# ScalarE's tanh of the preceding cell stands one gate later in the first step of an LSTM segment

## Chip, core and metric

The program runs on one core of one Trainium2 chip. The metric is the device time of one execution in microseconds (us); lower is better. Three engines matter here: TensorE (PE in the profile; PEld is its weight load), which multiplies matrices into PSUM; ScalarE (ACT), which applies sigmoid and tanh and reads PSUM; VectorE (DVE), which multiplies, adds and copies elementwise. GpSimd (POOL) and the DMA queues play no part in what the change touches. The engines run their own instruction streams and wait for each other by semaphores.

## What is computed

A graph layer pair, then windowed LSTMs over time, a layer norm, a graph attention and a second layer norm. The change lies in the LSTMs:

```python
def step(carry, x_t):
    h, c = carry
    g = x_t @ Wih.T + h @ Whh.T + bias
    i, f, gg, o = jnp.split(g, 4, axis=-1)
    c = jax.nn.sigmoid(f) * c + jax.nn.sigmoid(i) * jnp.tanh(gg)
    h = jax.nn.sigmoid(o) * jnp.tanh(c)
    return ((h, c), None)
...
for p in range(1, MAX_SKIP + 1):
    nw = Tv // p
    wins = h[:, :nw * p, :].reshape(Bv * nw, p, Hd)
    last = _lstm_last(Wih[p - 1], Whh[p - 1], bih[p - 1], bhh[p - 1], wins)
    idx = jnp.arange(nw) * p + (p - 1)
    h = h.at[:, idx, :].set(last.reshape(Bv, nw, Hd))
```

Here Bv is 32, Tv 256 and Hd 128. For p = 1 to 4, windows of p time steps run through an LSTM from a zero state, and the last state of each window replaces a row of h. In the first step of a window (s = 0) there is no h and no c, so the forget gate drops out and c is the product of input gate and candidate gate.

## The kernel before

**Steps.** The LSTM stage runs from about 89 to 358 us. Its work is cut into 33 steps, numbered n = 0 to 32 in the hand-written table ORDER: (p, job, s), where a job is a group of up to 32 windows and s the time step in them. The table begins (1,0,0), (1,1,0), (1,2,0), (1,3,0), (2,0,0), (1,4,0), (2,0,1), (2,1,0), (1,5,0), (2,1,1), (2,2,0), (1,6,0), (2,2,1), (3,0,0), (1,7,0), (3,0,1), (2,3,0). 17 of the 33 steps have s = 0 (a start step, the first LSTM step of a segment): n = 0 to 5, 7, 8, 10, 11, 13, 14, 16, 18, 21, 24, 27. Steps of different jobs alternate, so that one's chain runs beside another's matmuls.

**TensorE.** A step multiplies the state by four gates' weights (three at s = 0). State and weights are split in a high and a low part, and each gate adds up hi*hi, hi*lo and lo*hi, in two halves of up to 512 columns: six matmuls per gate from x, and six more from the recurrent h where s > 0. Each gate has two PSUM banks of its own and no second buffer, so the first matmul of gate g in step n+1 waits (gate_sb of g) until ScalarE has read gate g of step n. Gates are numbered I = 0 (input), G = 1 (candidate), F = 2 (forget), O = 3 (output). For p = 1 a gate is finished before the next begins (IN_TURN); for p > 1 the order is I hi, G hi, I lo, G lo, F, O (PASSES), and then the same from h. Its first matmul of a step also waits (h_high) for the high part of the step that wrote the rows of h that it reads, and the first low matmul (h_split) for the low part. For step 4, (2,0,0), that is step 1; step 6 needs the recurrent h of step 4, step 9 of step 7, step 12 of 10, step 15 of 13. In step 9 the forget gate also waits (graph_dve) for a small calculation of VectorE on the adjacency, adj_edge at L738, since both use the same PSUM banks.

**ScalarE.** One activation per gate (L563) and one tanh of the cell per step (L542, tanh_cell). Where step n+1 is not a start step, tanh_cell(n) follows gate O of step n. Where step n+1 is a start step, it is delayed into that step's gates: the change is about this place. tanh_cell(m) waits for c_ready of step m, the instruction of VectorE that wrote the cell. For p = 1 the cell lies in the tile of gate G itself (cell_of), with two buffers by the step's parity; so the G activation of step n overwrites what tanh_cell(n-2) reads.

**VectorE.** Its order is written out at L829 to L845. In step n: new_state(n-1) (o * tanh, L808, which waits for the tanh of step n-1, and the copy to the high part, L811 or L814), then new_cell(n) (L773, or L775, L777, L782 at s > 0) and low_state(n-1) (L823 or L826). If steps n-1 and n are both start steps new_cell(n) comes ahead of low_state(n-1), else behind it. Then set_up(n): pieces of the later stage, at n = 1 (L721 to L728), 8 (L736 to L738), 13 and 16.

In names of the rows below, gate, tanh_c, cell, h_rec_hi and h_rec_lo stand for several buffers; hT_hi and hT_lo are the two parts of h over time.

Of the kernel before, what the change touches and what calls it, by code (L numbers as in the profile page):

```python
# [23 lines left out]
GATE_I, GATE_G, GATE_F, GATE_O = range(4)  # L24
# [44 lines left out]
def build(nc, x, adjT, adj, layers, WihT, WhhT, bih, bhh, linear, heads, src, ends, out):  # L69
# [164 lines left out]
    def sem(name):  # L234
        return stacks["all"].enter_context(nc.semaphore(name))
# [16 lines left out]
    in_gate, keep_gate, c_ready, tanh_ready = (sem(s) for s in ("in_gate", "keep_gate", "c_ready", "tanh_ready"))  # L252
# [13 lines left out]
    def ge(eng, s, value):  # L266

        if isinstance(value, int) and value <= 0:
            return
        eng.wait_ge(s, value)  # L270
# [27 lines left out]
    def flat(t, nw):  # L298
        return t[:, :, 0:nw * HB]

    def starts_at(n):

        return n < NS and STEPS[n]["s"] == 0
# [187 lines left out]
    def _(act):  # L491
# [39 lines left out]
        def tanh_cell(m):  # L531

            st, par = STEPS[m], m % 2
            if m == NS - 1:

                for h in range(2):
                    act.wait_ge(c_ready, m + 1 + h)
                    nc.scalar.activation(flat(tanh_c[par], st["nw"])[:, h], flat(cell_of(st, par), st["nw"])[:, h],
                                         ACT.Tanh).then_inc(tanh_ready, 1)
                return  # L540
            act.wait_ge(c_ready, m + 1)
            nc.scalar.activation(flat(tanh_c[par], st["nw"]), flat(cell_of(st, par), st["nw"]), ACT.Tanh).then_inc(tanh_ready, 1)  # L542

        act.wait_ge(bias_ready, 1)
        for n, st in enumerate(STEPS):
            p, s, nw, par = st["p"], st["s"], st["nw"], n % 2
            for g in range(4):
                if g == GATE_F and s == 0:
                    continue

                act.wait_ge(gate_ps[g], (st["full"] if g == GATE_F else n) + 1)

                if g == GATE_O and n > 1:
                    ge(act, h_split, STEPS[n - 2]["kept"])
                    if STEPS[n - 2]["final"]:
                        act.wait_ge(last_h, 1)
                elif g != GATE_O:
                    ge(act, c_ready, n - 1)
                if g == GATE_O and n < 2:

                    act.wait_ge(graph_dve, GRAPH_ORDER)
                r = GATE_ROW[g]
                nc.scalar.activation(flat(gate[g][par], nw), ps[:, 2 * g:2 * g + 2, 0:nw * HB], GATE_FUNC[g],  # L563
                                     bias=bias_gate[:, p - 1, r:r + 1]).then_inc(gate_sb[g], 1)

                if g == GATE_I and n > 0 and s == 0:
                    tanh_cell(n - 1)
            if not starts_at(n + 1):
                tanh_cell(n)
# [710 lines left out]
```

## Time and profile before

| | |
|---|---|
| median of 3 runs | 509.7 us (509.64 to 511.19) |
| the profiled execution | 510.39 us, its span 508.5 us |
| busy in the span: PE, DVE, ACT | 461.4 us (91%), 374.4 us (74%), 311.2 us (61%) |
| granted TensorE clock, mean of the span | 0.962 |
| LSTM stage, 89 to 358 us: PE busy | 254.78 of 269.00 us |

The page lists busy time by engine, a line of tenths over 40 slices, the chain that ended last and the costliest groups of instructions with the idle time before them and who ended it. The trace behind it can be asked for a timeline of a stretch, for waits by engine and for busy time and granted clock by stretch. Ends of matmuls are modelled, so starts of matmuls are compared here.

### The profile page before, as it was taken

How to read it: one execution, taken by the hardware profiler on the slowest of the kernel's cores; microseconds unless marked ns; L12 is line 12 of the kernel's file. 1: busy time of each engine (PE TensorE's matmuls, PEld its weight loads, DVE VectorE, ACT ScalarE, POOL GpSimd, SP SyncE). 2: the span in 40 equal slices, each digit the busy share in tenths (PEclk: the TensorE clock that was granted, in tenths of full speed). 3: DMA queues.
4: the chain of work that ended last, by engine and by line, in shares of the span. 5: the costliest groups of instructions: out<-in, count | busy, mean ns of one | idle time of the engine just before them, and what ended most of it. 6: DMA issues, size and time to landing. Idle time of an engine off the chain costs nothing. (4 is left out here: it accounts for less than half of the span.)

```text
span 508.5 us, 7465 instructions
## 1 busy us (share of the span) xinstructions
PE 461.4 (91%) x2418; PEld 388.1 (76%) x2418; DVE 374.4 (74%) x767; ACT 311.2 (61%) x446; POOL 98.2 (19%) x105
## 2 busy tenths in 40 slices
PE   5999996989979899999999999998379999988992
PEld 5999895767857677778798878876268888977992
DVE  2777776399584867867667776546799999688886
ACT  4767655477646475464646445554768786624897
POOL 3454565000000000000000113201132232123330
PEclk9999999798999999999999999999579999989996
DMA  6612210000000000000000000000112120000223
GB/s 191 213 54 62 55 49 1 1 0 0 1 0 0 1 1 1 0 2 0 0 1 0 2 1 1 0 1 1 62 63 59 46 62 0 2 2 0 97 95 139
DMA packets 8522, 16.09 MB, mean 32 GB/s; under 512 B 1456, under 2 KB 1840, under 8 KB 8240
## 3 DMA queue, kind: packets, MB, share of 16 engines
q1 hardware_dynamic: 8496, 15.75, 9.6%
q8 instruction: 15, 0.25, 0.2%
q14 instruction: 11, 0.09, 0.1%
HBM read 11.56 MB, written 4.19 MB: 31 GB/s over the span
## 5 line engine op out<-in xcount | busy, mean ns | idle before, releaser
L563 ACT ACTIVATE gate<-ps,bias_gate 128x1024 f32<-128x1024 f32 (+1 forms) x115 | 119.4, 1085 | 79.6 <-PE ps L1003 78.9
L1003 PE MATMUL ps<-hT_hi,wl_hi 128*128 128x512 f32 (+1 forms) x230 | 75.1, 409 | 11.0 <-ACT gate L563 6.7
L1003 PE MATMUL ps<-hT_hi,wl_lo 128*128 128x512 f32 (+1 forms) x230 | 73.6, 402 | 0.0
L1003 PE MATMUL ps<-hT_lo,wl_hi 128*128 128x512 f32 (+1 forms) x230 | 69.9, 404 | 0.0
L452 POOL TENSOR_TENSOR h_whole<-hT_hi,hT_lo 128x1024 f32<-128x1024 f32 x6 | 15.0, 2501 | 254.0 <-PE ps L1003 254.0
L1003 PEld LDWEIGHTS ps<-hT_hi,wl_hi 128*128 128x128 f32 x230 | 43.1, 194 | 25.4 <-ACT gate L563 10.9
L808 DVE TENSOR_TENSOR gate<-gate,tanh_c 128x1024 f32<-128x1024 f32 (+1 forms) x31 | 37.2, 1200 | 31.2 <-ACT tanh_c L542 31.0
L1003 PEld LDWEIGHTS ps<-hT_lo,wl_hi 128*128 128x128 f32 x230 | 44.0, 193 | 11.1
L1003 PEld LDWEIGHTS ps<-hT_hi,wl_lo 128*128 128x128 f32 x230 | 44.0, 193 | 11.0
L775 DVE TENSOR_TENSOR gate<-gate 128x1024 f32<-128x1024 f32 (+1 forms) x16 | 19.5, 1216 | 42.3 <-ACT gate L563 42.3
L542 ACT ACTIVATE tanh_c<-cell 128x1024 f32<-128x1024 f32 (+1 forms) x24 | 24.4, 1018 | 29.4 <-DVE cell L773 15.2
L1003 PE MATMUL ps<-h_rec_hi,wl_hi 128*128 128x512 f32 (+1 forms) x128 | 38.6, 382 | 0.1
L1003 PE MATMUL ps<-h_rec_hi,wl_lo 128*128 128x512 f32 (+1 forms) x128 | 38.4, 381 | 0.0
L1003 PE MATMUL ps<-h_rec_lo,wl_hi 128*128 128x512 f32 (+1 forms) x128 | 35.7, 380 | 0.0
L458 POOL TENSOR_TENSOR x_lo<-x,x_hi 128x512 fp32r<-128x512 f32 x16 | 20.8, 1300 | 63.2 <-ACT x_hi L607 63.2
L1003 PE MATMUL ps<-scatter,vs 128*128 128x256 f32 x128 | 31.7, 396 | 0.0
L927 DVE TENSOR_SCALAR x<-y,mv,rstd 128x128 f32<-128x128 f32 (+1 forms) x64 | 29.1, 515 | 0.0
L1003 PEld LDWEIGHTS ps<-h_rec_hi,wl_hi 128*128 128x128 f32 x128 | 23.7, 188 | 5.3 <-DVE h_rec_hi L811 0.6
L412 POOL TENSOR_TENSOR x_lo<-xs,x_hi 128x512 fp32r<-128x512 f32 x16 | 20.7, 1292 | 35.2 <-ACT x_hi L503 35.2
L1003 PEld LDWEIGHTS ps<-h_rec_hi,wl_lo 128*128 128x128 f32 x128 | 23.8, 188 | 4.6
L1003 PEld LDWEIGHTS ps<-h_rec_lo,wl_hi 128*128 128x128 f32 x128 | 23.7, 188 | 4.5
L1003 PEld LDWEIGHTS ps<-scatter,vs 128*128 128x128 f32 x128 | 24.4, 200 | 3.1
(161 smaller groups left out, 968.4 us busy)
## 6 DMA issues: line engine op xcount, KB each, us to landing
xs<-in_x SPq DMA_DIRECT2D x32, 256.0 KB, 2.6
out<-res SPq DMA_DIRECT2D x14, 256.0 KB, 2.0
wl_raw<-in_WihT SPq DMA_DIRECT2D x1, 1024.0 KB, 5.0
wl_raw<-in_WhhT SPq DMA_DIRECT2D x1, 1024.0 KB, 4.9
out<-res_last SPq DMA_DIRECT2D x2, 256.0 KB, 2.0
adjT_raw<-in_adjT SPq DMA_DIRECT2D x1, 256.0 KB, 2.7
adj_raw<-in_adj SPq DMA_DIRECT2D x1, 256.0 KB, 2.9
layers_raw<-in_layers SPq DMA_DIRECT2D x1, 192.5 KB, 4.0
```

The source lines that it names most:

```text
L412: nc.gpsimd.tensor_tensor(x_lo[par][:, :, :, :], xs[par][:, :, :, :], x_hi[par][:, :, :, :].bitcast(F32), ALU.subtract).then_inc(x_split, 1)
L452: nc.gpsimd.tensor_tensor(whole, hi.bitcast(F32), lo.bitcast(F32), ALU.add).then_inc(sum_ready, 1)
L458: nc.gpsimd.tensor_tensor(x1_lo[par][:, :, :], x1[:, bass.ds(i - 2, 1)].rearrange("p k g d -> p (k g) d"), x1_hi[par][:, :, :].bitcast(F32 ...
L542: nc.scalar.activation(flat(tanh_c[par], st["nw"]), flat(cell_of(st, par), st["nw"]), ACT.Tanh).then_inc(tanh_ready, 1)
L563: nc.scalar.activation(flat(gate[g][par], nw), ps[:, 2 * g:2 * g + 2, 0:nw * HB], GATE_FUNC[g], bias=bias_gate[:, p - 1, r:r + 1]).then_in ...
L775: nc.vector.tensor_tensor(gg, gi, gg, ALU.mult).then_inc(in_gate, 1)
L808: nc.vector.tensor_tensor(go, go, th, ALU.mult).then_inc(h_ready, 1)
L927: last = nc.vector.tensor_scalar(dst_rows[:, g, :], y[1 - par][:, g, :], mv[1 - par][:, g, 0:1], rstd[1 - par][:, g:g + 1], ALU.subtract, ...
L1003: return nc.tensor.matmul(out_, lhsT, rhs, start=start, stop=stop, skip_group_check=True)
```

## The change

In a start step tanh_cell(n-1) is issued behind gate G instead of behind gate I. Since the G activation of step n now stands ahead of tanh_cell(n-1), a wait is written that tanh_cell(n-2) is done before G overwrites that buffer (tanh_ready, n-1). Nothing else moves: the same instructions, on the same engines.

```diff
@@ -556,6 +556,8 @@
                         act.wait_ge(last_h, 1)
                 elif g != GATE_O:
                     ge(act, c_ready, n - 1)
+                    if g == GATE_G:
+                        ge(act, tanh_ready, n - 1)
                 if g == GATE_O and n < 2:
 
                     act.wait_ge(graph_dve, GRAPH_ORDER)
@@ -563,7 +565,7 @@
                 nc.scalar.activation(flat(gate[g][par], nw), ps[:, 2 * g:2 * g + 2, 0:nw * HB], GATE_FUNC[g],
                                      bias=bias_gate[:, p - 1, r:r + 1]).then_inc(gate_sb[g], 1)
 
-                if g == GATE_I and n > 0 and s == 0:
+                if g == GATE_G and n > 0 and s == 0:
                     tanh_cell(n - 1)
             if not starts_at(n + 1):
                 tanh_cell(n)
```

ScalarE, step 3 and the head of step 4, before. In gate0_1, 0 is the gate and 1 the buffer (parity of the step):

```order
L563 ACTIVATE gate0_1<-ps,bias_gate 128x1024 [waits c_ready,gate_ps0]
L542 ACTIVATE tanh_c0<-gate1_0 128x1024 [waits c_ready]
L563 ACTIVATE gate1_1<-ps,bias_gate 128x1024 [waits c_ready,gate_ps1]
L563 ACTIVATE gate3_1<-ps,bias_gate 128x1024 [waits h_split,gate_ps3]
L563 ACTIVATE gate0_0<-ps,bias_gate 128x1024 [waits c_ready,gate_ps0]
```

The same place after the change:

```order
L565 ACTIVATE gate0_1<-ps,bias_gate 128x1024 [waits c_ready,gate_ps0]
L565 ACTIVATE gate1_1<-ps,bias_gate 128x1024 [waits tanh_ready,c_ready,gate_ps1]
L542 ACTIVATE tanh_c0<-gate1_0 128x1024 [waits c_ready]
L565 ACTIVATE gate3_1<-ps,bias_gate 128x1024 [waits h_split,gate_ps3]
L565 ACTIVATE gate0_0<-ps,bias_gate 128x1024 [waits c_ready,gate_ps0]
```

Gate G (gate1_1) has passed the tanh of step 2 and its wait for c_ready of step 2.

TensorE, from the head of step 4, before and after alike but for the line number (here before), down to its first low matmuls:

```order
L1003 MATMUL ps<-hT_hi,wl_hi 128x512 [waits gate_sb0,h_high]
L1003 MATMUL ps<-hT_hi,wl_hi 128x512
L1003 MATMUL ps<-hT_hi,wl_lo 128x512 x2
L1003 MATMUL ps<-hT_hi,wl_hi 128x512 [waits gate_sb1]
L1003 MATMUL ps<-hT_hi,wl_hi 128x512
L1003 MATMUL ps<-hT_hi,wl_lo 128x512 x2
L1003 MATMUL ps<-hT_lo,wl_hi 128x512 [waits h_split]
L1003 MATMUL ps<-hT_lo,wl_hi 128x512 x3
```

Nothing of TensorE moved: gate_sb1 is the read of gate G of step 3, h_high and h_split are the parts of step 1 (gate O of this step waits for gate_sb3 behind these rows).

ScalarE, steps 7 and 8, before:

```order
L563 ACTIVATE gate0_1<-ps,bias_gate 128x1024 [waits c_ready,gate_ps0]
L542 ACTIVATE tanh_c0<-cell0 128x1024 [waits c_ready]
L563 ACTIVATE gate1_1<-ps,bias_gate 128x1024 [waits c_ready,gate_ps1]
L563 ACTIVATE gate3_1<-ps,bias_gate 128x1024 [waits h_split,gate_ps3]
L563 ACTIVATE gate0_0<-ps,bias_gate 128x1024 [waits c_ready,gate_ps0]
L542 ACTIVATE tanh_c1<-cell1 128x1024 [waits c_ready]
L563 ACTIVATE gate1_0<-ps,bias_gate 128x1024 [waits c_ready,gate_ps1]
L563 ACTIVATE gate3_0<-ps,bias_gate 128x1024 [waits h_split,gate_ps3]
```

The same place after the change:

```order
L565 ACTIVATE gate0_1<-ps,bias_gate 128x1024 [waits c_ready,gate_ps0]
L565 ACTIVATE gate1_1<-ps,bias_gate 128x1024 [waits tanh_ready,c_ready,gate_ps1]
L542 ACTIVATE tanh_c0<-cell0 128x1024 [waits c_ready]
L565 ACTIVATE gate3_1<-ps,bias_gate 128x1024 [waits h_split,gate_ps3]
L565 ACTIVATE gate0_0<-ps,bias_gate 128x1024 [waits c_ready,gate_ps0]
L565 ACTIVATE gate1_0<-ps,bias_gate 128x1024 [waits tanh_ready,c_ready,gate_ps1]
L542 ACTIVATE tanh_c1<-cell1 128x1024 [waits c_ready]
L565 ACTIVATE gate3_0<-ps,bias_gate 128x1024 [waits h_split,gate_ps3]
```

Both tanhs (of steps 6 and 7) now stand behind one more gate activation. VectorE's order, which waits for them, is unchanged; here its rows of before from the cell of step 7 to adj_edge:

```order
L773 TENSOR_TENSOR cell1<-gate0_1,gate1_1 128x1024 [waits gate_sb1,gate_sb0]
L808 TENSOR_TENSOR gate3_1<-gate3_1,tanh_c1 128x1024 [waits gate_sb3,tanh_ready]
L811 CAST h_rec_hi1<-gate3_1 128x1024 [waits h_ready]
L773 TENSOR_TENSOR gate1_0<-gate0_0,gate1_0 128x1024 [waits gate_sb1,gate_sb0]
L823 TENSOR_TENSOR h_rec_lo1<-gate3_1,h_rec_hi1 128x1024 [waits h_high]
L736 TENSOR_TENSOR picked<-ps,dst_edge 128x256 [waits graph_pe]
L737 TENSOR_REDUCE adj_edge<-picked 128x1 [waits graph_dve]
L736 TENSOR_TENSOR picked<-ps,dst_edge 128x256 [waits graph_dve]
L737 TENSOR_REDUCE adj_edge<-picked 128x1 [waits graph_dve]
L738 TENSOR_SCALAR adj_edge<-adj_edge 128x2 [waits graph_dve]
```

The calculation for which step 9's forget gate waits stands behind the product with the tanh of step 7 (L808).

## Rows read from the trace of the kernel before

**Rows 1.** TensorE's waits, 89 to 358 us: us in total, times, longest
```profile
PE ps L1003 <- ACT gate L563: 6.7, 8, 1.8
PE ps L1003 <- DVE adj_edge L738: 3.1, 1, 3.1
```

**Rows 2.** Timeline, TensorE where it waited: start, us, what, [idle before <-releaser]
```profile
113.25 0.75 PE L1003 MATMUL ps<-hT_hi,wl_hi 128*128 128x512 f32 x2 [1.80 <-ACT gate L563]
150.38 0.69 PE L1003 MATMUL ps<-hT_hi,wl_hi 128*128 128x512 f32 x2 [3.06 <-DVE adj_edge L738]
170.17 0.72 PE L1003 MATMUL ps<-hT_hi,wl_hi 128*128 128x512 f32 x2 [1.46 <-ACT gate L563]
191.89 0.74 PE L1003 MATMUL ps<-hT_hi,wl_hi 128*128 128x512 f32 x2 [1.55 <-ACT gate L563]
...
250.47 0.74 PE L1003 MATMUL ps<-hT_hi,wl_hi 128*128 128x512 f32 x2 [0.81 <-ACT gate L563]
```

**Rows 3.** Timeline ahead of TensorE's wait in step 12
```profile
163.40 3.12 ACT L563 ACTIVATE gate<-ps,bias_gate 128x1024 f32<-128x1024 f32 x3
...
165.64 0.65 PE L1003 MATMUL ps<-hT_lo,wl_hi 128*128 128x512 f32 x2
...
168.05 1.06 ACT L542 ACTIVATE tanh_c<-cell 128x1024 f32<-128x1024 f32 x1 [1.53 <-DVE cell L773]
169.02 2.11 ACT L563 ACTIVATE gate<-ps,bias_gate 128x1024 f32<-128x1024 f32 x2
```

**Rows 4.** Timeline, steps 1 to 4: gates and tanh, and VectorE's parts of step 1
```profile
99.61 0.65 PE L1003 MATMUL ps<-hT_lo,wl_hi 128*128 128x512 f32 x2
99.85 1.05 ACT L542 ACTIVATE tanh_c<-gate 128x1024 f32<-128x1024 f32 x1
...
109.21 0.76 DVE L814 CAST hT_hi<-gate 128x512 fp32r<-128x512 f32 x2
110.32 0.65 PE L1003 MATMUL ps<-hT_hi,wl_hi 128*128 128x512 f32 x2
111.02 1.29 DVE L826 TENSOR_TENSOR hT_lo<-gate,hT_hi 128x512 fp32r<-128x512 f32 x2
```

**Rows 5.** Timeline, steps 7 to 9: from gate I of step 7 to adj_edge
```profile
136.40 1.11 ACT L563 ACTIVATE gate<-ps,bias_gate 128x1024 f32<-128x1024 f32 x1 [1.30 <-PE ps L1003]
137.41 1.05 ACT L542 ACTIVATE tanh_c<-cell 128x1024 f32<-128x1024 f32 x1
138.49 1.23 DVE L808 TENSOR_TENSOR gate<-gate,tanh_c 128x1024 f32<-128x1024 f32 x1 [1.77 <-ACT tanh_c L542]
...
144.10 1.23 DVE L808 TENSOR_TENSOR gate<-gate,tanh_c 128x1024 f32<-128x1024 f32 x1 [1.12 <-ACT tanh_c L542]
...
150.06 0.17 DVE L738 TENSOR_SCALAR adj_edge<-adj_edge 128x2 f32<-128x2 f32 x1
```

**Rows 6.** Timeline, the recurrent h of step 13 and its first use in step 15
```profile
192.60 0.69 DVE L811 CAST h_rec_hi<-gate 128x1024 fp32r<-128x1024 f32 x1
194.35 1.22 DVE L823 TENSOR_TENSOR h_rec_lo<-gate,h_rec_hi 128x1024 fp32r<-128x1024 f32 x1
196.78 0.62 PE L1003 MATMUL ps<-h_rec_hi,wl_hi 128*128 128x512 f32 x2
198.63 1.08 PE L1003 MATMUL ps<-h_rec_lo,wl_hi 128*128 128x512 f32 x4
```

**Rows 7.** Stretches: bounds, length, PE busy (matmuls), PEld, DVE, ACT, POOL, PEclk, DMA
```profile
115.00:118.00 3.00, 3.00 (x9) 2.33 (x8) 2.46 (x4) 2.96 (x3) 0.00 (x0) 0.50 0.00 0
150.00:154.00 4.00, 3.62 (x15) 2.95 (x16) 3.48 (x7) 0.00 (x0) 0.00 (x0) 1.00 0.00 0
```

**Rows 8.** Timeline, TensorE at the slow clock and behind it
```profile
114.33 1.53 PE L1003 MATMUL ps<-hT_lo,wl_hi 128*128 128x512 f32 x4
...
118.21 0.65 PE L1003 MATMUL ps<-hT_hi,wl_hi 128*128 128x512 f32 x2
119.64 0.64 PE L1003 MATMUL ps<-hT_hi,wl_hi 128*128 128x512 f32 x2
```

## The prediction

> **What bounds the kernel.** I read the page first: TensorE is busy 91% of the span, and in the LSTM stage 254.8 of 269.0 us. So a step costs what its matmuls cost, and ScalarE and VectorE matter only where TensorE waits for them. The waits of TensorE in that stage are few: eight, 6.7 us in all, for a gate activation of ScalarE, and one of 3.1 us for adj_edge [rows 1]. Then the timeline, to see where they stand. Five of the nine are long: 1.80 (step 4), 3.06 (step 9), 1.46 (step 12), 1.55 (step 15) and 0.81 us (step 22); four of 0.2 to 0.3 us make up the rest of the eight, 6.7 - 5.62 = 1.1 [rows 1, 2].
>
> What is the gate waited for? In step 12 TensorE has done the first four matmuls (gate I) and wants gate G's banks, which ScalarE must have read for step 11. ScalarE reads G of step 11 only at 169.02, because the tanh of step 10 stands ahead of it, and that waited 1.53 us for VectorE's cell and then took 1 us itself; TensorE resumes at 170.17, at the end of that G [rows 2, 3]. Gate G's matmuls for step 11 had been started by 165.9 and were over by 166.3 [rows 3]. The eight waits are all of this form: a start step's G stands behind the tanh of the step before. So the change aims at a wait that is on TensorE's path.
>
> **What it removes.** With G ahead of the tanh, G of step 11 follows gate I directly. The three activations from 163.40 are G and O of step 10 and I of step 11, about 1.0 us apart, so G starts near 166.5 and ends by 167.6, ahead of the 168.7 (170.17 less 1.46) at which TensorE wants it [rows 2, 3]. The 1.46 us go whole. What is late next is gate O of step 11, which now follows the tanh: tanh at 169.1 (168.05 and the 1.0 us of the next part), O read by about 171.2; TensorE wants O's banks only 14 matmuls later, 3.4 us at 0.24 us each [rows 8], at 172.1. Nearly 1 us is left. The same working holds for step 15 (1.55), step 22 (0.81) and the four short ones (1.1), where the late tanh is one activation of 1.0 us away from costing anything. Sum: 1.46 + 1.55 + 0.81 + 1.1 = **4.9 us** gained.
>
> **What it adds.** Each tanh of a start step comes one activation later, 1.0 us: the pitch from a gate to the next instruction, 136.40 to 137.41 [rows 5]. In p = 1 steps, where G's matmuls end 1.46 us behind I's, it comes later still: in step 1 the tanh began at 99.85, while G's last pair began at 99.61 and so ended near 100.3; G first, then the tanh, puts it at 101.3, 1.46 us later [rows 4]. VectorE waits for the tanh with L808 and everything queued behind it (the high part, the next cell, the low part, the set-up pieces) moves with it. Mostly that is cover: the states are needed a step or more later. Two places are not covered.
>
> Step 9: its forget gate waits for adj_edge. That chain hangs on the tanhs: tanh of step 6 at 137.41, L808 at 138.49, then VectorE without a break to the cell of step 7, the tanh of step 7, which waits for that cell, L808 at 144.10, 1.12 us after VectorE ran dry for that tanh, and without a break to L738 at 150.06, with TensorE waiting 3.06 us for it [rows 2, 5]. With the tanh of step 6 at 138.4 all of it moves by 1.0 us; the tanh of step 7 waits for the cell anyway, so the G of step 8 now ahead of it fits in beside that wait and adds nothing. TensorE's arrival doesn't move. **Cost 1.0 us**, and the wait becomes 4.1.
>
> Step 4: the 1.80 us are not won. Its first matmul waits for the high part of step 1, its low ones for the low part. These ended at 109.97 and 112.31, with the first matmul at 110.32 [rows 4]. Moved by 1.46 they end at 111.4 and 113.8. So TensorE waits about 1.2 us at the head of the step, runs I and G, and waits some 0.4 us more for the low part: 1.6 in place of 1.8. **Gain 0.2 to 0.3 us**; the bounds are 1.8 (VectorE's set-up at step 1 absorbs the lateness, though the rows show no idle time there) and -0.5 (another semaphore's delay at each wait).
>
> The new wait for tanh_ready costs nothing: tanh of step n-2 has O of step n-1 and I of step n between it and G, over 2 us; without these it would cost the 1.05 us of a tanh. No instruction is added or removed, no DMA and no queue of SyncE or GpSimd is passed.
>
> **The clock.** After the 1.80 us wait the granted clock was 0.50, that is 1.2 GHz, from about 115 to 118; after the wait of 3.06 us it stayed at 1.00, 2.4 GHz [rows 2, 7]. The ten matmuls from 114.33 to 118.21 took 3.88 us, and at full clock six take 1.43, so ten 2.4 [rows 8]: a slow spell costs **1.5 us**. After the change the step 4 wait is cut in two with gates between, each piece below the 1.80, and no spell stood behind the 3.06: I take its spell as gone, -1.5. The wait in step 9 grows to 4.1, longer than any in the stage: I take one spell behind it, +1.5. The bounds are 0 (3.06 had none) and 3.0 (two on end). The Trainium skill (TensorE: Matmul & The Clock Gate, "HAM oscillation — how this bites in real kernels") says that idle stretches between matmuls put the array back to the slow clock, so that the first work behind each is slow. The 1.80 row agrees, the 3.06 row does not, so length alone doesn't settle it; by the page the step 9 wait speaks against this change.
>
> **Sum.** Against the profiled execution, 510.39: -4.9 - 0.25 + 1.0 - 1.5 + 1.5 = -4.1, so 506.3. That execution lies 0.7 above the median of 509.7; a median of the changed kernel should be as far below its like: **505.6 us**.
>
> **Rivals.**
> *A, better:* no slow spell behind step 9, as none stood behind 3.06 us, or step 4 is won whole. 505.6 - 1.5 = 504.1. For it: the row at 150 us. Against: a wait a third longer.
> *B, the clock takes some back:* the slow spell of step 4 stays (1.6 us of idling is left of 1.8), and step 9's comes too. 505.6 + 1.5 = 507.1. For it: the pieces lie close together.
> *C, wait for wait:* in steps 12 and 15 TensorE comes 1.5 us earlier to the recurrent h, and VectorE delivers 1.0 later. In step 15 the high part was ready at 193.29 for a use at 196.78, the low part at 195.57 for 198.63 [rows 6]: 3.5 and 3.1 us of room, of which 2.5 are used up. Some 0.5 us is left. If VectorE's chain is later by as much again, those two gains go: 505.6 + 3.0 = 508.6. In the other steps there is more room, since fewer set-up pieces stand in VectorE's queue.
> *D, slower:* one mechanism, VectorE's lateness in the p = 1 steps passed on: its chain per step (L808, L814, L773, L826: 1.23 [rows 5] + 0.76 [rows 4] + 1.2 for a product of the same size + 1.29 [rows 4] = 4.5 us) is as long as TensorE's 18 matmuls (4.3 us at 0.24), so a lateness of 1.5 isn't worked off in steps 1 to 5, and every start step next to another adds its own 1.0 us. It decides once the lateness passes the 3.5 us of room: then TensorE waits for states in steps 6, 9, 12 and 15 as long as it did for gates, none of the 4.9 is won, and step 9's 1.0 and its spell of 1.5 come on top. 509.7 + 2.5 = 512.2. Against it: steps 6 and 9, with 48 matmuls of x and h (some 11 us), give VectorE idle time in which it catches up; L808 in step 7 waited 1.77 us [rows 5].
> That the change doesn't do what it says is ruled out: the order of instructions shows it.
>
> **Chances.** Forecast 0.53, A 0.14, B 0.15, C 0.11, D 0.07. The range takes in forecast, A and B, with 0.3 us at either end for the rounding of pitches, and some of what C would be if one step only is hit: 503.8 to 508.0. A measurement of this kernel tells about 0.3%, 1.5 us, from no change. Faster by more than that is below 508.2: forecast, A, B, 0.82; within it, C, 0.11; slower, D, 0.07.
>
> **What would show it.** In the changed profile TensorE's waits for gate activations should be near zero, from 6.7; the wait for adj_edge near 4.1 with a slow clock behind it for 3 us; in step 4 a wait of about 1.2 us for L814's high part and a short one for L826. L808's waits for tanh_c should grow by about 1 us per start step. In step 15 no wait for h_rec. The forecast is wrong if waits for states appear in steps 12 or 15, if O's banks are waited for in their place, or if slow spells appear at more than one place.

## The result, and the profile after

| | median of its runs, us | lowest to highest |
|---|---|---|
| before | 509.67 | 508.91 to 511.19 |
| changed | 502.22 | 501.5 to 504.3 |

The ratio is 0.9855, with a 95% interval of 0.9829 to 0.9881: faster by 7.4 us. The forecast was 505.6, its range ended at 503.8. The sign was right, the gain was 1.8 times the 4.1 us of the sum. The profiled execution took 502.62 us, its span 500.8, against 510.39 and 508.5; the mean granted clock was 0.971 against 0.962.

The page of the changed kernel, part 1 (engine, busy us, share, instructions): VectorE's and ScalarE's busy times moved by 1.3 and 0.1 us, TensorE's fell by 3.6, with the same matmuls. Part of that is time at the slow clock. Another part is the cost of waits, some of which is drawn as busy time: late_only below has the slow clock in the same places as the kernel before's copy, and its TensorE is busy 459.3 us against 461.5. The rest of the gain is idle time that went.

```profile
PE 457.8 (91%) x2418; PEld 387.5 (77%) x2418; DVE 375.7 (75%) x767; ACT 311.3 (62%) x446; POOL 99.5 (20%) x105
```

TensorE's waits of the changed kernel, 92 to 348 us (us in total, times, longest), which answer to [rows 1]. The eight waits for a gate are gone; the wait for adj_edge is longer by 1.1; one for the high part of step 1 is new.

```profile
PE ps L1005 <- DVE adj_edge L740: 4.2, 1, 4.2
...
PE ps L1005 <- DVE hT_hi L816: 1.3, 1, 1.3
```

The timeline at step 12, which answers to [rows 3]. The block of three is gate O of step 10 and gates I and G of step 11, without a stop (gate G of step 10 has moved ahead of the tanh before the block). The tanh of step 10 waits its 1.53 us behind gate G of step 11, no longer ahead of it, and TensorE goes from one gate's matmuls to the next's 0.49 us later:

```profile
165.21 3.13 ACT L565 ACTIVATE gate<-ps,bias_gate 128x1024 f32<-128x1024 f32 x3
...
168.74 0.65 PE L1005 MATMUL ps<-hT_hi,wl_lo 128*128 128x512 f32 x2
169.23 0.65 PE L1005 MATMUL ps<-hT_hi,wl_hi 128*128 128x512 f32 x2
169.87 1.06 ACT L542 ACTIVATE tanh_c<-cell 128x1024 f32<-128x1024 f32 x1 [1.53 <-DVE cell L775]
170.83 1.10 ACT L565 ACTIVATE gate<-ps,bias_gate 128x1024 f32<-128x1024 f32 x1
```

The timeline of steps 1 to 4, which answers to [rows 4]. The last row is the first low matmuls. Step 4 is entered after 1.29 us of waiting for the high part, in place of 1.80 for gate G in the middle of the step:

```profile
100.18 1.05 ACT L542 ACTIVATE tanh_c<-gate 128x1024 f32<-128x1024 f32 x1
...
109.54 0.76 DVE L816 CAST hT_hi<-gate 128x512 fp32r<-128x512 f32 x2
110.35 0.76 PE L1005 MATMUL ps<-hT_hi,wl_hi 128*128 128x512 f32 x2 [1.29 <-DVE hT_hi L816]
111.35 1.29 DVE L828 TENSOR_TENSOR hT_lo<-gate,hT_hi 128x512 fp32r<-128x512 f32 x2
112.69 1.24 PE L1005 MATMUL ps<-hT_lo,wl_hi 128*128 128x512 f32 x4
```

The timeline of steps 7 to 9, which answers to [rows 5]. Gates I and G of step 7 now stand ahead of the tanh of step 6, for which VectorE waits 2.77 us instead of 1.77:

```profile
133.60 2.12 ACT L565 ACTIVATE gate<-ps,bias_gate 128x1024 f32<-128x1024 f32 x2 [1.30 <-PE ps L1005]
135.61 1.06 ACT L542 ACTIVATE tanh_c<-cell 128x1024 f32<-128x1024 f32 x1
136.69 1.23 DVE L810 TENSOR_TENSOR gate<-gate,tanh_c 128x1024 f32<-128x1024 f32 x1 [2.77 <-ACT tanh_c L542]
...
148.27 0.17 DVE L740 TENSOR_SCALAR adj_edge<-adj_edge 128x2 f32<-128x2 f32 x1
148.58 1.19 PE L1005 MATMUL ps<-hT_hi,wl_hi 128*128 128x512 f32 x2 [4.18 <-DVE adj_edge L740]
```

The timeline of step 15, which answers to [rows 6]. The low part now ends at 195.55, at its first use; the loading of weights waits 0.18 us. The prediction had left 0.5 us of room here. None was left, and 0.18 us was missing:

```profile
192.59 0.69 DVE L813 CAST h_rec_hi<-gate 128x1024 fp32r<-128x1024 f32 x1
193.84 0.63 PE L1005 MATMUL ps<-h_rec_hi,wl_hi 128*128 128x512 f32 x2
194.33 1.22 DVE L825 TENSOR_TENSOR h_rec_lo<-gate,h_rec_hi 128x1024 fp32r<-128x1024 f32 x1
195.60 0.76 PEld L1005 LDWEIGHTS ps<-h_rec_lo,wl_hi 128*128 128x128 f32 x4 [0.18 <-DVE h_rec_lo L825]
195.69 1.10 PE L1005 MATMUL ps<-h_rec_lo,wl_hi 128*128 128x512 f32 x4
```

Stretches of the changed kernel (columns as in [rows 7]; the last but two is the granted clock). Behind the wait for adj_edge stand 6 us at 0.50. At the head of the LSTM stage, where the profile of before had 0.50, it is 1.00, though nothing that was changed lies ahead of it:

```profile
88.00:91.00 3.00, 1.68 (x12) 1.32 (x10) 1.67 (x2) 1.02 (x1) 0.00 (x0) 1.00 0.00 0
148.00:151.00 3.00, 2.42 (x6) 1.97 (x7) 2.86 (x6) 0.00 (x0) 0.00 (x0) 0.50 0.00 0
151.00:154.00 3.00, 3.00 (x9) 2.32 (x8) 0.82 (x2) 0.00 (x0) 0.00 (x0) 0.50 0.00 0
```

Laying the starts of the same matmuls side by side gives the whole difference of the two profiled spans (508.45 and 500.83 us):

| stretch | predicted, us | changed less before, us |
|---|---|---|
| before the LSTM stage (it begins at 90.17, was 89.16) | 0 | +1.01 |
| head of the LSTM stage, slow clock in the first profile only | 0 | -2.11 |
| step 4: its waits and the slow spell behind | -0.25 - 1.5 | -1.65 |
| a small stall ahead of step 9 | 0 | -0.16 |
| step 9, wait for adj_edge | +1.0 | +1.11 |
| slow spell behind it | +1.5 | +2.60 |
| from there to the end of the stage: the late gate waits | -4.9 | -6.86 |
| stages behind the LSTMs | 0 | -1.56 |
| sum | -4.15 | -7.62 |

Two things stand out. The gate waits brought 2 us more than their idle time. And 2.7 us (+1.01 - 2.11 - 1.56) lie in stretches that no edit touches; those that the change touches brought 5.0 us in this pair of profiles, since the late gate waits gave more and the slow spell took more than predicted. Most of the 1.56 is, by my estimate, one more slow spell: at 377.5 to 381 us the kernel before ran at the slow clock, while the same place of the changed kernel (371.3 to 374.8 us) ran at 1.00.

```profile
377.50:381.00 3.50, 3.50 (x12) 2.81 (x11) 2.77 (x13) 1.87 (x4) 1.05 (x1) 0.52 0.21 75
```

### The profile page after: what moved, and what is told of

Read it like the earlier page. It is cut to its first block and busy times, and to the rows that moved or that the text cites. A ratio compares the mean times of both kernels' runs of the same rounds, so it can differ in the third digit from the quotient of the medians.

```text
span 500.8 us, 7465 instructions
## 1 busy us (share of the span) xinstructions
PE 457.8 (91%) x2418; PEld 387.5 (77%) x2418; DVE 375.7 (75%) x767; ACT 311.3 (62%) x446; POOL 99.5 (20%) x105
## 5 line engine op out<-in xcount | busy, mean ns | idle before, releaser
L1005 PE MATMUL ps<-hT_hi,wl_hi 128*128 128x512 f32 (+1 forms) x230 | 73.7, 403 | 6.8 <-DVE adj_edge L740 4.2
```

The lines of the kernel that those rows point to most:

```text
L1005: return nc.tensor.matmul(out_, lhsT, rhs, start=start, stop=stop, skip_group_check=True)
```

## Experiments

Every kernel below was timed beside runs of the kernel before on the same chip, and the ratios are to those; there were three chips, with medians of 509.4 to 510.1 us for the kernel before. The copies came first, with the two halves of the change. Theory P: the profile's idle column counts less than a wait costs, so the late steps alone are worth about 6.9 us. Rival Q: they are worth 4.9, and the rest is the clock's luck.

**c_before** and **c_after** are the kernel before and the changed one once more.

> The kernel before, once more, for its own scatter and for the slow clock at the head of the LSTM stage (88 to 94 us in the profile of before, absent in the profile of the changed kernel, though the code ahead of it is the same). Theory P (the waits for gates cost more than the profile's idle column, since that column counts from a matmul's modelled end, 0.40 us, and not from the 0.24 us at which the next could start): times 508.9 to 511.2, and no run near 505. Rival Q (over 3 us of the 7.5 us gained are slow clock outside of what the change touches, which falls differently from run to run): some runs at 505 to 507 with a mean clock of 0.97, and the head is at full clock in some profiles.

Measured: 509.5 us, ratio 0.9988 (0.9972 to 1.0004). Of its runs, those with a granted clock of 0.961 to 0.967 took 509.65 to 510.99 us, those with 0.972 took 508.35 to 509.35, and those between took 508.55 to 509.83. One and the same program moves by about 2.5 us, and the time goes with the share of slow clock that a run happens to get.

> The changed kernel, once more. P: 501.5 to 504.3, 7 to 8 us below the kernel before on the same chip, with clock about 0.971. Q: the scatter reaches up to 506 in runs whose head has the slow clock, and the difference to before shrinks to 4 or 5 us.

Measured: 503.15 us, ratio 0.9865 (0.9842 to 0.9889). Here too 0.964 went with 503.6 to 503.8, and 0.971 with 501.5 to 503. Its waits were 1.01 us in step 4 and 4.17 in step 9. The gain of the change is repeatable: 6.4 us in this pair (6.9 against all runs of the kernel before on that chip), 7.4 in the first.

**late_only** has the new order from step 10 on:

```diff
-                if g == GATE_G and n > 0 and s == 0:
+                if g == (GATE_G if n >= 10 else GATE_I) and n > 0 and s == 0:
```

> The tanh stands behind gate G only in start steps n of 10 and above (10, 11, 13, 14, 16, 18, 21, 24, 27); in 1 to 8 it stands as before. Keeps the wait for adj_edge at 3.1 us and step 4's 1.8 us. P: gains the 4.9 us of my sum and 2 us more, 6.9 in all from step 9 on, by the distance of matmul starts; so about 503 us, near the changed kernel, which won 1.7 in step 4 and lost 0.95 + 2.6 in step 9. Q: gains the 4.9 only, 505.

Measured: 502.6 us, ratio 0.9855 (0.983 to 0.9881). The whole gain is here. Why it is more than the idle time, the timelines tell. From the kernel before (its copy), step 9's restart, one long and one short wait, and the first matmul of the next stage:

```profile
150.36 0.72 PE L1003 MATMUL ps<-hT_hi,wl_hi 128*128 128x512 f32 x2 [3.04 <-DVE adj_edge L738]
...
167.97 0.66 PE L1003 MATMUL ps<-hT_hi,wl_lo 128*128 128x512 f32 x2
170.13 0.72 PE L1003 MATMUL ps<-hT_hi,wl_hi 128*128 128x512 f32 x2 [1.50 <-ACT gate L563]
170.69 0.65 PE L1003 MATMUL ps<-hT_hi,wl_lo 128*128 128x512 f32 x2
...
207.07 0.64 PE L1003 MATMUL ps<-hT_hi,wl_lo 128*128 128x512 f32 x2
207.97 0.76 PE L1003 MATMUL ps<-hT_hi,wl_hi 128*128 128x512 f32 x2 [0.26 <-ACT gate L563]
208.56 0.65 PE L1003 MATMUL ps<-hT_hi,wl_lo 128*128 128x512 f32 x2
...
359.00 1.08 PE L1134 MATMUL ps<-ident,h_pair 128*128 128x128 f32 x4 [5.08 <-ACT h_pair L574]
```

The same places in late_only:

```profile
150.30 0.72 PE L1005 MATMUL ps<-hT_hi,wl_hi 128*128 128x512 f32 x2 [3.04 <-DVE adj_edge L740]
...
167.88 0.65 PE L1005 MATMUL ps<-hT_hi,wl_lo 128*128 128x512 f32 x2
168.37 0.65 PE L1005 MATMUL ps<-hT_hi,wl_hi 128*128 128x512 f32 x2
168.85 0.65 PE L1005 MATMUL ps<-hT_hi,wl_lo 128*128 128x512 f32 x2
...
203.34 0.64 PE L1005 MATMUL ps<-hT_hi,wl_lo 128*128 128x512 f32 x2
203.82 0.64 PE L1005 MATMUL ps<-hT_hi,wl_hi 128*128 128x512 f32 x2
204.29 0.64 PE L1005 MATMUL ps<-hT_hi,wl_lo 128*128 128x512 f32 x2
...
351.95 1.09 PE L1136 MATMUL ps<-ident,h_pair 128*128 128x128 f32 x4 [5.08 <-ACT h_pair L576]
```

A pair of matmuls is said to last 0.65 us, yet the next pair starts 0.48 us after it: the rows overlap by 0.17, and a wait is counted only from the end of the row. At 170.13 the pair starts 2.16 us after the one before, against 0.49 without the wait: 1.67, where the column says 1.50. The restarted pair then takes 0.56 to the next one instead of 0.48. Together 1.75 for an idle time of 1.50. The short wait costs 0.90 - 0.48 + 0.59 - 0.47 = 0.54 for a column of 0.26. From step 9's restart to the next stage it is 208.64 against 201.65 us, 6.99 apart, over seven waits with an idle column of 4.9 in sum. That is 0.3 us more for each on average, 0.25 for the wait of 1.50 and 0.28 for that of 0.26, at full clock in both kernels. P holds, Q falls.

**early_only** has the new order up to step 5 and the old one behind it:

```diff
-                if g == GATE_G and n > 0 and s == 0:
+                if g == (GATE_G if n <= 5 else GATE_I) and n > 0 and s == 0:
```

> The tanh stands behind gate G only in start steps 1 to 5; from 7 on as before. P and Q alike: the early part alone gives back 0.2 us in step 4 and the slow clock behind it where there was one, 0 to -1.7 us, the wait for adj_edge stays at 3.1; 508 to 509.7. If it were 505 or below, the gain would come from the p = 1 steps, against both.

Measured: 509.59 us, ratio 0.9994 (0.9974 to 1.0013): no gain. Its profile has the wait for adj_edge at 3.04 us, as before, but this time with a slow clock behind it. Its stretch at 148 us, and behind it that of the kernel before's copy at 150 us:

```profile
148.00:151.00 3.00, 3.00 (x11) 2.33 (x9) 2.18 (x5) 0.00 (x0) 0.00 (x0) 0.69 0.00 0
```

```profile
150.00:153.00 3.00, 2.64 (x11) 2.14 (x12) 2.86 (x7) 0.00 (x0) 0.00 (x0) 1.00 0.00 0
```

A wait of the same length is followed by either clock. What steps 1 to 5 win at step 4 can be lost again behind step 9: from that restart to the next wait it is 21.03 us here and 19.77 in the kernel before's copy, 1.3 us of slow clock.

**Which tanh makes adj_edge late?** My working blamed the tanh of step 6 (now behind gate G of step 7). **not_7** gives that one its old place:

```diff
-                if g == GATE_G and n > 0 and s == 0:
+                if g == (GATE_I if n == 7 else GATE_G) and n > 0 and s == 0:
```

> The changed kernel with one start step undone: in step 7 the tanh (of step 6) stands behind gate I again. Theory P (step 9's wait for adj_edge grew because the tanh of step 6 came one activation later, nothing else): TensorE's wait for adj_edge falls from 4.17 to 3.1 us, waits for gates stay at zero; 503.15 - 1.1 = 502.0, and down to 500 where the slow clock behind the wait goes too. Rival R (the tanh of step 7 behind gate G of step 8 lengthened it): the wait stays at 4.2 and the time at 503.

Measured: 502.58 us, ratio 0.9859 (0.9831 to 0.9887), and the wait stayed at 4.09, as R had it. The timeline of not_7 shows why: the cell of step 7 is ready at 139.91 (138.69 + 1.22), but ScalarE has begun gate G of step 8 at 139.86, and the tanh of step 7 comes only at 140.87.

```profile
138.69 1.22 DVE L775 TENSOR_TENSOR cell<-gate 128x1024 f32<-128x1024 f32 x1
139.86 1.11 ACT L565 ACTIVATE gate<-ps,bias_gate 128x1024 f32<-128x1024 f32 x1 [0.30 <-PE ps L1005]
140.87 1.05 ACT L542 ACTIVATE tanh_c<-cell 128x1024 f32<-128x1024 f32 x1
...
148.22 1.19 PE L1005 MATMUL ps<-hT_hi,wl_hi 128*128 128x512 f32 x2 [4.09 <-DVE adj_edge L740]
```

**not_7_8** then gives both their old places:

```diff
-                if g == GATE_G and n > 0 and s == 0:
+                if g == (GATE_I if n in (7, 8) else GATE_G) and n > 0 and s == 0:
```

> The changed kernel with two start steps undone, 7 and 8: the tanh of step 6 and that of step 7 each stand behind gate I again. Theory T (either gate G alone is enough to make adj_edge 1 us later, since the tanh of step 7 can start only when both the cell of step 7 and the gate ahead of it are done; the later of the two counts, not their sum): the wait falls from 4.1 to 3.0 us, which undoing step 7 alone did not do. 502.7 - 1.1 = 501.6, less what slow clock goes. Rival U (the wait grew for a cause outside these two, such as the lateness handed on from steps 1 to 5): the wait stays at 4.1.

Measured: 502.38 us, ratio 0.9862 (0.9843 to 0.9882). In its timeline the wait is back at 3.04:

```profile
148.64 1.03 PE L1005 MATMUL ps<-hT_hi,wl_hi 128*128 128x512 f32 x2 [3.04 <-DVE adj_edge L740]
```

So gate G of step 8, ahead of the tanh of step 7, is enough to make adj_edge 1 us late (not_7), and with gate G of step 7 too it is no later (4.18). That gate G of step 7 alone would do the same was not run. The changed kernel's timeline speaks for it: there the cell of step 7 is ready only at 141.18 (139.96 + 1.22) and its tanh starts at 141.22, so that gate G of step 8, begun at 140.13, costs next to nothing on top. The time doesn't show the 1.05 us against c_after (0.8 us between the medians, within both intervals).

**Is the wait for adj_edge worth removing?** **rows7** issues the pieces that end in adj_edge one step earlier, with the change; **rows7_before** does so without it. Everything is still computed.

```diff
-            if n == ROWS_STEP:
+            if n == ROWS_STEP - 1:
                 set_up_rows()
```

> The changed kernel with VectorE's adj_edge calculation (L738 to L740) taken up one step earlier, behind the cell of step 7 instead of step 8. Its inputs are ready there (TensorE's product for it ends near 139). P: the calculation ends near 143 instead of 148, ahead of TensorE's arrival at 144, so the wait of 4.17 us goes, with 0.28 us for pitch and restart and the slow spell of 2.5 us behind it: 503.15 - 7.0 = 496.2. The state of step 7 comes about 1 us later and has room. Rival S (VectorE's chain takes its place): a wait for h_rec or for the low part of step 7 or 8 of 1 us or more appears in steps 9 to 10, and the time is 498 or above.

Measured: 495.71 us, ratio 0.9724 (0.9696 to 0.9753). In its timeline adj_edge is there 1.2 us ahead of the matmul that needs it, and between the head of the stage (1.35 us for hT_hi) and its end no wait above 0.15 us is left but 1.0 us for the high part in step 4:

```profile
141.76 0.17 DVE L740 TENSOR_SCALAR adj_edge<-adj_edge 128x2 f32<-128x2 f32 x1
...
143.09 0.65 PE L1005 MATMUL ps<-hT_hi,wl_hi 128*128 128x512 f32 x2
```

Against c_after it is 7.4 us faster. By the starts of matmuls 4.3 of it lie at step 9's start. From there to the next stage it is 201.53 us against 203.97 in c_after, so c_after's slow spell cost 2.4 us with the slower first pair; against the first profile of the changed kernel (204.21) the same stretch gives 2.7.

> The same move of adj_edge in the kernel before. P: the wait of 3.04 us and its 0.28 us go, and what slow clock stood behind it in some runs: 510.1 - 3.3 = 506.8, down to 505.5. The eight waits for gate activations stay, 6.7 us by the idle column. The difference of rows7 to this one is the change without step 9's price: 8 to 9 us, more than the change won in the kernel before (7.0).

Measured: 503.76 us, ratio 0.9891 (0.9861 to 0.9921): 5.8 us below before, where I expected 3 to 4. The medians thus put 5.8 us on a wait of 3.1. Some 0.3 of the rest is what a wait costs above its idle time. The slow spell that sometimes follows it (2 of 5 profiles, 1.3 us in early_only) explains some 0.5 more by my estimate, and about 2 us stay unexplained. All gate waits stay, and without adj_edge's wait the change brings 503.76 - 495.71 = 8.05 us.

**rows7_late** is rows7 with the new order from step 10 only (the edit of late_only).

> With adj_edge taken up one step earlier, the change in start steps of 10 and above only. Asks what the change is worth in steps 1 to 8 once adj_edge is out of the way. T: step 4 waits 1.80 for gate G instead of 1.0 for the high part of step 1, so 0.8 us of waiting more than in rows7 (495.7), and in runs with a slow spell behind it 1.5 more: 496.5 to 498. Rival: the early part is worth nothing, 495.7.

Measured: 499.41 us, ratio 0.9807 (0.9779 to 0.9834), above the expectation and 3.7 us above rows7, with intervals that don't overlap. So the early part of the change is worth something once nothing at step 9 can take it back, 3.7 us by the medians (rows7 ran on another chip). The profiles show half of it: from the first matmul of the LSTM stage to the first of the next it is 257.36 us here and 255.49 in rows7, 1.9 apart. Its profile has step 4's gate wait of 1.79 us at 111.54, and this stretch behind it:

```profile
111.00:114.00 3.00, 2.46 (x8) 1.95 (x9) 2.97 (x5) 1.85 (x3) 0.00 (x0) 0.78 0.00 0
114.00:117.00 3.00, 3.00 (x11) 2.32 (x10) 2.10 (x4) 2.99 (x4) 0.00 (x0) 0.65 0.00 0
```

**How far can the tanh go?** **behind_o** puts it behind gate O, a second activation later, to bring rival D's mechanism out:

```diff
-                if g == GATE_G and n > 0 and s == 0:
+                if g == GATE_O and n > 0 and s == 0:
```

> The tanh stands one gate later still, behind gate O, in every start step: doubles the lateness of VectorE's chain. P: adj_edge's wait grows by another 1.0 to 5.2, step 4's wait for the high part of step 1 by 1.0 to 1.5, and in step 15 the 0.5 us of room that I left are overdrawn, so a wait for h_rec of about 0.5 appears there and hardly anywhere else: 503.15 + 1.0 + 1.2 + 0.8 = 506. Rival D (lateness is passed on through the start steps): waits for states in steps 6, 9, 12 and 15 of 1 us and more each, 509 or above.

Measured: 511.94 us, ratio 1.0038 (1.0014 to 1.0061), slower than before, above both expectations' sums (506; 509 or more). Its timeline has waits of both kinds. For gates it is 2.5 us in all, the longest 1.48 us for O's banks in step 5: ScalarE sat idle for 2.47 us ahead of that gate O, until VectorE had written the low part (hT_lo); in the changed kernel this idle time was 0.20 us, in the kernel before there was none. Neither expectation had that. For the recurrent h it waits in steps 6 and 15, and adj_edge is waited for 5.51 us at 156.05.

```profile
120.44 1.11 ACT L565 ACTIVATE gate<-ps,bias_gate 128x1024 f32<-128x1024 f32 x1 [2.47 <-DVE hT_lo L828]
...
121.61 0.74 PE L1005 MATMUL ps<-hT_hi,wl_hi 128*128 128x512 f32 x2 [1.48 <-ACT gate L565]
...
131.09 0.74 PE L1005 MATMUL ps<-h_rec_hi,wl_hi 128*128 128x512 f32 x2 [1.23 <-DVE h_rec_hi L813]
...
201.89 0.73 PE L1005 MATMUL ps<-h_rec_hi,wl_hi 128*128 128x512 f32 x2 [0.34 <-DVE h_rec_hi L813]
```

D's mechanism is real and lay one activation away, though only step 6 waited over 1 us for a state that D named; behind gate G the low part in step 15 cost 0.18 us.

**A version that beats both.** In rows7 the only wait was step 4's for the high part of step 1, behind VectorE's set-up at step 1. **rows7_ends3** issues that set-up two steps later:

```diff
-            if n == ENDS_STEP:
+            if n == ENDS_STEP + 2:
                 set_up_ends()
```

> rows7, and VectorE's other set-up piece (L723 to L730, 2.7 us) taken up behind step 3 instead of step 1. T (in step 4 TensorE waits for parts of step 1 because this piece stands ahead of them on VectorE): the parts of step 1 come 2.7 us earlier, the wait of 1.0 us and the shorter one for the low part go, 1.7 us with their pitch and restart: 495.7 - 1.7 = 494.0, LSTM stage without one long wait. Rival: the 2.7 us reappear as a wait for the state of step 3 or 4, in step 6 (h_rec) or for gate O's banks: 495.5 to 496.

Measured: 494.05 us, ratio 0.9708 (0.9684 to 0.9733), the lowest median of all, 15.4 us below before. Its interval overlaps that of rows7; by the starts of matmuls its LSTM stage is 1.45 us shorter (254.04 against 255.49). Behind the head of the stage TensorE waits for a gate once, 0.39 us in step 6, and otherwise never above 0.15 us.

## Why the prediction was right in sign and too small

**The late gate waits: -4.9 in the prediction, -7.0 measured. This is the term that failed.** The mechanism was right in every part: G moved ahead, all seven waits went whole, no other wait took their place, gate O's banks were in time. The size was taken from the idle column, and that column doesn't hold what a wait costs: it starts at the modelled end of the matmul ahead, 0.17 us behind the time at which a next one could have started, and it doesn't see the 0.1 us that the first pair after a wait is slower. It is 0.3 us a wait, 2.1 for seven. With 7.0 in place of 4.9 the sum gives 503.5, already outside the range of 503.8 to 508.0, and with the early half at 0 (next points) in place of its +0.75 it gives 502.75, half a microsecond from the result. The prediction had the pitch of 0.24 us at hand, and matmul rows of 0.65 for two [rows 3, 8]; it used the one for room and never laid it beside the other.

**Step 4: -0.25 - 1.5 in the prediction, -1.65 in the profile.** The high part was waited for 1.29 us (forecast 1.2), the low part some 0.3 start to start (forecast 0.4), no slow spell followed: right as worked out. It shows in the time only where step 9 takes nothing back: 3.7 us between the medians of rows7 and rows7_late, of which the profiles account for 1.9.

**adj_edge: +1.0, measured +1.1.** The number was right, and for the changed kernel so was the working: the tanh of step 6 makes the cell of step 7 late, and gate G of step 8 fits in beside the wait for that cell. What I didn't see is that this gate G does the same harm when the cell is on time: in not_7 it starts 0.05 us before the cell is ready.

**The spell behind it: +1.5 in the prediction, +2.6 in the profile**, 2.4 by c_after against rows7. I priced it by ten matmuls from [rows 8], the length of the only spell in view; this one held the clock at 0.50 for 6 us of profile. But the kernel before can have a spell there as well: its profile showed none behind 3.06 us, early_only's did behind 3.04. So what counts in the medians is how much more often, or longer, the clock falls behind 4.2 than behind 3.1 us, and no profile tells that. In the pair of profiles the whole early half (step 4, adj_edge, both spells) is a loss of 1.9 us. By the medians it was worth nothing that can be measured: c_after and late_only took 503.15 and 502.6, and early_only, which has only its steps 1 to 5, has a ratio of 0.9994. The prediction had it at +0.75.

**The rivals.** A's time of 504.1 was nearest, but not its mechanism: the spell came. C priced 0.5 us of room in step 15; the room was just used up (0.18 us of stall), and the gains of steps 12 and 15 stayed. D did not occur behind gate G and did behind gate O. B did not occur. The new wait for tanh_ready cost nothing that any profile shows.

**What stays open.** Of the 7.6 us between the two profiles, 2.7 lie where the programs are alike, mostly two slow spells that only the first profile has. The one at the head of the stage is chance as far as the profiles tell, since the kernels are alike up to there and it came in 4 of 13. The other, near 377 us, is in both profiles of the kernel before and in neither of the changed kernel, and whether the change has a part in it is not known. The medians (7.4 and 6.4 us) differ by more than the 5.0 us that the touched stretches brought in the profiles, and how often each spell comes was not measured. Why the clock fell where it did was not tried. Nor was the size of a spell as a function of what stands ahead of it.

## What to carry to other kernels

Where an in-order engine both frees PSUM banks for TensorE and does a step that waits for a third engine, put the bank-freeing instruction first; one place was worth 1.4% here, and one place further on lost it all, because then the states came late, and with them gate O and adj_edge. Price a removed wait by start to start against an undisturbed stretch of the same matmuls, not by the idle column, and expect an extra for each wait (0.3 us here), so that many small ones count. And look at the wait that the change makes longer: moving that one calculation a step earlier was worth as much again as the change.

## What the runs showed of the chip that I had not expected

The slow clock does not follow from a wait's length alone. Over thirteen profiles the clock fell behind step 4's gate wait of 1.8 us in 5 of 5, behind adj_edge's 3.04 to 3.06 us in 2 of 5, behind 4.1 us and more in 4 of 4 (with 5.51 among them), and never behind a single wait of 1.0 to 1.55 us inside the stage. In behind_o step 4 waited 1.79 us as well, for the high part and at its head, and no slow clock followed. At the head of the LSTM stage, behind waits of 1.8 and 1.3 us with 1.7 us of matmuls between them in every profile, it was slow in 4 of 13, with the same instructions ahead of it. Here is that stretch of the kernel before's copy, and then of early_only, whose order first differs in step 1, behind it:

```profile
88.00:91.00 3.00, 1.78 (x4) 1.49 (x5) 1.94 (x5) 0.96 (x1) 0.00 (x0) 0.50 0.00 0
```

```profile
88.00:91.00 3.00, 1.68 (x8) 1.12 (x8) 1.68 (x4) 1.02 (x1) 0.00 (x0) 1.00 0.00 0
```

The Trainium skill (TensorE: Matmul & The Clock Gate, "HAM oscillation — how this bites in real kernels") ties the slow clock to idle stretches of the array between matmuls. The waits above 4 us agree; the same wait of 3.04 us with 0.69 in one profile and 1.00 in another shows that here the length does not decide it. A spell cost 1.3 to 2.6 us, and single runs of one program differ by 2.5 us, which is not far below the 3.4 us by which the forecast missed.
